# First group norm of an attention and convolution block: one channel tile at a time, fewer steps, another order of loads and first products

**Trace summary.** The page is one execution under the profiler, slowest core; times in us unless marked ns, Lnnn a source line. Parts: engine busy times, 40 slices in busy tenths (PEclk is TensorE's granted clock), DMA queues, the critical chain, the costliest instruction groups (busy, mean ns, idle before and its releaser), DMA issues.

```text
span 297.1 us, 3666 instructions; the slowest of 8 cores (295.1 to 297.1 us)
## 1 busy us (share of the span) xinstructions
PE 279.1 (94%) x1225; PEld 227.9 (77%) x1225; DVE 219.2 (74%) x359; ACT 171.1 (58%) x208; POOL 134.3 (45%) x122
## 2 busy tenths in 40 slices
PE   7798989999996999899999989999999999989994
PEld 5576868878885888688778868888888788767894
DVE  1998799888775667986888698689675949585153
ACT  1476667776674567675857667674544886123001
POOL 5493386855524354533743455363224496031001
PEclk9799999999999899999999999999999999999999
DMA  7970400050004000500311051032101010000034
GB/s 189 305 257 2 95 13 0 5 124 4 14 7 119 18 1 3 125 18 1 89 39 18 1 124 21 1 77 47 20 1 18 1 21 1 0 0 2 0 141 143
DMA packets 14371, 15.35 MB, mean 52 GB/s; under 512 B 7952, under 2 KB 8976, under 8 KB 14224
## 3 DMA queue, kind: packets, MB, share of 16 engines
q1 hardware_dynamic: 14080, 14.85, 20.3%
q10 hardware_dynamic: 272, 0.26, 0.3%
HBM read 7.41 MB, written 2.13 MB: 32 GB/s over the span
## 4 chain that ended last, share of the span: by engine, by line
PE 68%; DMA 12%; DVE 10%; SPq 3%; issue 3%; ACT 1%; DVEq 0%; ACTq 0%
PE ring L744 8%; PE ob L781 7%; PE ob L777 7%; PE ob L778 7%; PE st L755 7%; PE st L762 7%; DMA bounce<-rect 5%; DMA qa<-qs 5%; PE ring L277 4%; PE ring L278 4%; PE ring L279 4%; DMA x<-x 2%; SPq L358 2%; DVE pl L1013 1%; DVE kvql L1057 1%
## 5 line engine op out<-in xcount | busy, mean ns | idle before, releaser
L492 POOL TENSOR_TENSOR pl<-pf,ph 128x512 fp32r<-128x512 f32 x64 | 86.4, 1350 | 108.7 <-ACT ph L621 108.5
L1088 DVE TENSOR_REDUCE nmax<-ring 128x1 f32<-128x512 f32 x120 | 80.7, 684 | 22.4 <-PE ring L744 21.7
L621 ACT ACTIVATE ph<-st 128x1024 fp32r<-128x1024 f32 x64 | 65.7, 1027 | 45.5 <-PE ob L781 45.5
L618 ACT ACTIVATE pf<-st 128x1024 f32<-128x1024 f32 x64 | 65.8, 1028 | 17.3 <-PE st L762 13.7
L1013 DVE TENSOR_TENSOR pl<-pf,ph 128x512 fp32r<-128x512 f32 x64 | 63.2, 989 | 0.9 <-ACT ph L621 0.5
L744 PE MATMUL ring<-ka,qa 128*128 128x512 f32 x120 | 49.4, 415 | 6.7 <-DMA qa<-qs 6.0
L755 PE MATMUL st<-qa,ka 128*128 128x512 f32 x128 | 51.5, 402 | 0.0
L762 PE MATMUL st<-qb,kb 65*128 65x512 f32 x128 | 51.4, 401 | 0.0
L781 PE MATMUL ob<-pl,v 128*128 128x512 f32 x128 | 50.5, 394 | 0.4 <-DVE pl L1013 0.4
L777 PE MATMUL ob<-ph,v 128*128 128x512 f32 x128 | 50.8, 397 | 0.0
L778 PE MATMUL ob<-ph,v 128*128 128x512 f32 x128 | 50.3, 393 | 0.0
(11 more groups left out here) (198 smaller groups left out, 374.9 us busy)
## 6 DMA issues: line engine op xcount, KB each, us to landing
qa<-qs SPq DMA_DIRECT2D x28, 128.0 KB, 3.0
x<-x SPq DMA_DIRECT2D x4, 512.0 KB, 7.0
qb<-qs SPq DMA_DIRECT2D x14, 128.0 KB, 2.4
rbc<-bounce SPq DMA_DIRECT2D x14, 128.0 KB, 3.3
out<-x SPq DMA_DIRECT2D x7, 256.0 KB, 2.2
wo_raw<-out_w SPq DMA_DIRECT2D x1, 1024.0 KB, 16.9
pf<-query_w SPq DMA_DIRECT2D x1, 768.0 KB, 11.7
core_raw<-core_w SPq DMA_DIRECT2D x1, 576.0 KB, 13.9
```

The source lines that it names most:

```text
L492: pool.tensor_tensor(pl[:, g % 2, cols], pf[:, g % 2, cols], ph[:, g % 2, cols].bitcast(F32), ALU.subtract).then_inc(low_pool, 1)
L618: act.activation(pf[:, g % 2, :], scores, ACT.Exp).then_inc(exp_full, 1)
L621: act.activation(ph[:, g % 2, :], scores, ACT.Exp).then_inc(exp_hi, 1)
L1088: dve.tensor_reduce(nmax2[:, t, j:j + 1], ring_bank(item), AX.X, ALU.max, negate=True).then_inc(max_read, 1)
```

**Starting point.**

- median of 3 runs: 297.54 us (296.76 to 297.60)
- profiled execution: time, span of the slowest core: 298.85 us, 297.1 us
- spans of the eight cores: 295.1 to 297.1 us
- busy, share of the span: TensorE, VectorE, ScalarE, GpSimd: 94%, 74%, 58%, 45%
- chain that ended last, by engine: TensorE 68%, DMA 12%, VectorE 10%, issue 3%

**Task.**

```python
def _gn(v, G=32, eps=1e-5):                 # group norm: 512 channels in 32 groups of 16
    g = v.reshape(B_, G, C_ // G, H_, W_)
    m = jnp.mean(g, axis=(2, 3, 4), keepdims=True)
    s = jnp.var(g, axis=(2, 3, 4), keepdims=True)
    return ((g - m) / jnp.sqrt(s + eps)).reshape(v.shape)

# x: (8, 512, 32, 32), f32; n, m run over 1024 pixels, 8 heads of 64, one key and one value head
x = x + attention(_gn(x))    # q, k, v products, softmax over m, product with v, out projection
x = x + conv3x3(_gn(x))      # the weight in three factors: 512->128, 3x3 128->128, 128->512, + bias
```

**Change tried.**

- Both group norms go by single channel tiles. The sum of the means before the averaging product is gone: TensorE averages the four partial means of a tile, and VectorE sums the four results, which also gives the kept mean. A second averaging matrix `avg_var` carries the factor of the variance, and eps comes in as one more product (`avg_var` by `eps_part`), so that VectorE's `* -PARTS/N + eps` is gone.
- Loads: image tiles 0 and 1, half of the first weights, image tile 2, the two halves of tile 3 apart, the other half of the weights. `first_raw` shares memory with `core_raw` and is loaded later (s == 4).
- The centred second half of each tile, of which GpSimd takes the low part, is made by ScalarE and no longer by GpSimd, in two buffers in turn.
- First products: for each channel tile the three high x high products (queries, keys and values of both halves), then the three with the low weights, then the three with the low image. Before it was three passes per output.
- Warm-ups: 9 at the start, 2 beside each of the first two tiles' statistics, 1 before and 1 after each of their variances. Before: 12, 4, 4, 2.
- On VectorE the work of the four tiles is interleaved in another order, and the low part of the last quarter of the other heads' query weights comes after the low keys.

```diff
-            for c in range(CT):
-                load_x(c)
-            sp.dma_start(kvq_raw, kvq_w).then_inc(kvq_loaded, 16)
+            load_x(0, slice(0, HGT), slice(0, N), x_loaded[0])
+            load_x(1, slice(0, HGT), slice(0, N), x_loaded[1])
+            load_weights(0)
+            load_x(2, slice(0, HGT), slice(0, N), x_loaded[2])
+            load_x(3, slice(0, ROWS), half(0), x_loaded[3])
+            load_x(3, slice(ROWS, HGT), half(1), x_end_loaded)
+            load_weights(1)
...
@@ GpSimd @@
-            centre(n1, 0, centred)
-            inverse_deviation(n1, 0)
-            centred_low(n1, 0, centred)
-            centre(n1, 1, centred)
-            centred_low(n1, 1, centred)
-            inverse_deviation(n1, 1)
-            centre(n1, 2, centred)
-            centred_low(n1, 2, centred)
-            centre(n1, 3, centred)
-            centred_low(n1, 3, centred)
+            for c in range(CT):
+                inverse_deviation(n1, c)
+                centred_low(n1, c, centred[c % 2])
...
@@ ScalarE @@
+            def centred_full(c):
+                if c >= 2:
+                    act.wait_ge(n1.low_pool, c - 1)
+                act.activation(centred[c % 2], x1[:, c, half(1)], ACT.Identity, bias=n1.neg_mean[:, c:c + 1]
+                               ).then_inc(n1.centred_done, 1)
...
-            centred_high(n1, 0)
-            centred_high(n1, 1, (0,))
-            first_weights_high(0)
-            centred_high(n1, 1, (1,))
-            first_weights_high(1)
-            centred_high(n1, 2)
-            centred_high(n1, 3)
-            first_weights_high(2)
-            first_weights_high(3)
+            act.wait_ge(consts_ready, 3)
+            act.activation(avg_var[:], neg_avg[:], ACT.Copy, scale=-float(PARTS) / N).then_inc(avg_ready, 1)
+            for c in range(CT):
+                centred_high(n1, c)
+                if c < CT - 1:
+                    centred_full(c)
+                first_weights_high(c)
+            centred_full(CT - 1)
...
@@ TensorE @@
-            def group_mean(norm, b, bank):
-                t = norm.batches[b]
-                pe.wait_ge(norm.msum_done, b + 1)
-                pe.matmul(bank[:, 0:t.stop - t.start], neg_avg[:], norm.msum[:, t], start=True, stop=True
+            def group_mean(norm, c, bank):
+                pe.wait_ge(norm.stat_done, (c + 1) * HALVES)
+                pe.matmul(bank[:, 0:PARTS], neg_avg[:], norm.stats[:, c, :, 1], start=True, stop=True
                           ).then_inc(norm.mean_made, 1)
...
+            def variance_within(norm, c, bank):
+
+                pe.wait_ge(norm.stat_done, (c + 1) * HALVES)
+                pe.matmul(bank[:, 0:PARTS], avg_var[:], eps_part[:], start=True, stop=False)
+                pe.matmul(bank[:, 0:PARTS], avg_var[:], norm.stats[:, c, :, 2], start=False, stop=False)
+
+            def group_variance(norm, c, bank):
+                pe.wait_ge(norm.spread_done, c + 1)
+                pe.matmul(bank[:, 0:PARTS], avg_var[:], norm.spread[:, c, :], start=False, stop=True
                           ).then_inc(norm.var_made, 1)
...
+            def first_products(c):
+
+                banks = [(ring_bank(("queries", 0)), slice(P, 2 * P), 0), (kv_bank[0], slice(0, P), 0),
+                         (kv_bank[1], slice(0, P), 1)]
+                pe.wait_ge(n1.w_hi, c + 1)
+                pe.wait_ge(n1.high_done, 2 * c + 2)
+                for bank, cols, j in banks:
+                    pe.matmul(bank, kvqh[:, c, cols], xh[:, c, half(j)], start=(c == 0), stop=False)
+                if c > 0:
+                    first_variance(c + 1)
+                pe.wait_ge(n1.w_lo, c + 1)
+                for bank, cols, j in banks:
+                    pe.matmul(bank, kvql[:, c, cols], xh[:, c, half(j)], start=False, stop=False)
+                pe.wait_ge(n1.low_dve, c + 1)
+                for bank, cols, j in banks:
+                    if j == 1:
+                        pe.wait_ge(n1.low_pool, c + 1)
+                    mm = pe.matmul(bank, kvqh[:, c, cols], xl[:, c, half(j)], start=False, stop=(c == CT - 1))
+                    if c == CT - 1:
+                        mm.then_inc(ring_made if cols.start else kv_made, 1)
...
+            def first_mean(c):
+                if c >= CT:
+                    return
+                if c > 0:
+                    pe.wait_ge(n1.mean_kept, c)
+                group_mean(n1, c, ob[:, 0, :])
+                if c > 0:
+                    pe.wait_ge(n1.vsum_done, c)
+                variance_within(n1, c, ob[:, 1, :])
...
             pe.wait_ge(ones_ready, 1)
-            warm_up(WARM_BEFORE_MEAN[0], st_bank[3])
-            pe.wait_ge(consts_ready, 8)
-            group_mean(n1, 0, ob[:, 0, :])
-            variance_within(n1, 0, ob[:, 1, :])
-            warm_up(WARM_BEFORE_VARIANCE, st_bank[3])
-            group_variance(n1, 0, ob[:, 1, :])
-            warm_up(WARM_BEFORE_MEAN[1], st_bank[3])
...
-            warm_up(WARM_BEFORE_PRODUCTS, st_bank[3])
...
+            warm_up(WARM_BEFORE_TILE[0], st_bank[3])
+            pe.wait_ge(consts_ready, 3)
+            pe.wait_ge(avg_ready, 1)
+            for c in range(2):
+                pe.wait_ge(n1.stat_done, 2 * c + 1)
+                warm_up(WARM_BESIDE_STATISTICS, st_bank[3])
+                if c == 0:
+                    pe.wait_ge(consts_ready, 5)
+                first_mean(c)
+                warm_up(WARM_BESIDE_SPREAD, st_bank[3])
+                first_variance(c)
+                warm_up(WARM_BESIDE_SPREAD, st_bank[3])
+            pe.wait_ge(consts_ready, 9)
+            first_products(0)
+            for c in range(1, CT):
+                first_mean(c + 1)
+                first_products(c)
...
@@ VectorE @@
-            def mean_sum(norm, b):
-                t = norm.batches[b]
-                dve.wait_ge(norm.stat_done, t.stop * HALVES)
-                dve.tensor_reduce(norm.msum[:, t], norm.stats[:, t, :, 1], AX.X, ALU.add).then_inc(norm.msum_done, 1)
...
-                dve.wait_ge(norm.vsum_done, b + 1)
-                dve.tensor_scalar(norm.gvar[:, t], norm.vsum[:, t], -float(PARTS) / N, EPS, ALU.mult, ALU.add
-                                  ).then_inc(norm.var_kept, 1)
+            def mean_and_spread(norm, c, bank):
+
+                dve.wait_ge(norm.mean_made, c + 1)
+                dve.tensor_reduce(norm.neg_mean[:, c:c + 1], bank[:, 0:PARTS], AX.X, ALU.add).then_inc(norm.mean_kept, 1)
...
+            half_statistics(0, 0)
+            half_statistics(0, 1)
+            mean_and_spread(n1, 0, mean_bank)
+            half_statistics(1, 0)
+            variance(n1, 0, var_bank)
+            half_statistics(1, 1)
+            mean_and_spread(n1, 1, mean_bank)
+            centred_low(n1, 0)
+            first_weights_low(0)
+            variance(n1, 1, var_bank)
+            half_statistics(2, 0)
+            half_statistics(2, 1)
+            mean_and_spread(n1, 2, mean_bank)
+            first_weights_low(1)
+            half_statistics(3, 0)
+            centred_low(n1, 1)
+            variance(n1, 2, var_bank)
+            half_statistics(3, 1)
+            mean_and_spread(n1, 3, mean_bank)
+            first_weights_low(2)
+            centred_low(n1, 2)
+            variance(n1, 3, var_bank)
+            first_weights_low(3)
+            centred_low(n1, 3)
+            for c in range(CT - 1):
+                query_weights_low(c)
...
             lo(ka[KD:P, half(0)], kv_bank[0][0:KD, :], ka[0:KD, half(0)], k_lo)
+            query_weights_low(CT - 1)
...
-            mean_sum(n2, 3)
             scaled_low(n2, 2, w1l[:, 2, :], first_raw[:, 2, :], w1h[:, 2, :])
-            spreads(n2, 3, ring[:, 0, :])
+            mean_and_spread(n2, 3, ring[:, 0, :])
```

More of the change, by code:

```diff
@@ L51, in build_program @@
     STATS_AT = {(12, 3): 0, (13, 1): 1, (13, 3): 2, (14, 1): 3}
-    MSUM_AT = {(13, 1): 0, (14, 1): 1}
     MEAN_AT, SPREAD_AT = {(13, 2): 0, (14, 2): 1}, {(13, 2): 0, (14, 2): 1}
@@ L70, in build_program @@
     ADDED_BY_DVE = [n for n in range(RESULTS) if n not in ADDED_BY_POOL]
-    WARM_BEFORE_MEAN, WARM_BEFORE_VARIANCE, WARM_BEFORE_PRODUCTS = (12, 4), 4, 2
+    WARM_BEFORE_TILE, WARM_BESIDE_STATISTICS, WARM_BESIDE_SPREAD = (9, 0), 2, 1
     WARM_BEFORE_FIRST_FACTOR = 2
@@ L107, in build_program @@
         core_raw = sb("core_raw", [P, TAPS, P])
-        first_raw = sb("first_raw", [P, CT, P])
         ident = sb("ident", [P, P])
-        neg_avg = sb("neg_avg", [P, P])
+        neg_avg, avg_var = sb("neg_avg", [P, P]), sb("avg_var", [P, P])
+        eps_part = sb("eps_part", [P, PARTS])
         bias_col = sb("bias_col", [P, CT])
@@ L121, in build_program @@
         last_raw = onorm[:]
+        first_raw = core_raw[:, CT:2 * CT, :]
         v_full, q_full = rbc[:, 0, :].rearrange("p (m n) -> p m n", n=KD), rbc[:, 1, :]
         kv_full = osum[:].rearrange("p a b -> p (a b)")
-        centred = osum[:, 0, :]
+        centred = [osum[:, 0, :], osum[:, 1, :]]
```

(149 more changed lines are left out.)

2 lines of the change are left out of this document (removed).

**Predicted.** The prediction took VectorE to bound the kernel at the start, until the first largest-score product. Start +1.0 us, second norm +0.4 us within attention and -0.4 us at the end: sum +1.0 us, 298.5 us, range 296.0 to 299.8 us.

**Outcome.** Change in run time: +1.4%.

The changed kernel takes 301.73 us (median of 4 runs, 300.20 to 301.81) against 297.38 us before (median of 4), a ratio of 1.0144 with a 95% interval of 1.0107 to 1.0181: 4.3 us slower. The profiled execution took 300.20 us, its slowest core's span is 298.3 us. Of all the executions behind this document two (324.09 and 319.21 us), in which the four cores of one die had a mean granted clock of 0.82 to 0.91, are left out of every time and ratio.

A forecast was written before the change was run, and what follows sets the result against it.

The forecast's parts named there:

- +1.0 us at the start: Stage up to the first largest-score product: new VectorE idle time outweighs savings, so it ends 1.0 us later.
- nothing in sum for the second norm: Second norm: +0.4 us for eps products within attention against -0.4 us at the end.
- the one term that made the sum positive: First stage, up to the first largest-score product: claimed +1.0 us, the whole of the forecast sum.
- VectorE's added waits for TensorE: First stage: VectorE stands in three round trips to TensorE that other work used to fill, each some 0.6 us.
- The small terms of the start: First stage: some 3.3 us new VectorE idle time, against about 0.9 us of moved query weights and perhaps 1.4 us.
- The new round trips from VectorE to TensorE: First stage: three round trips, each some 0.6 us, 0.42 us from product to result plus hand-overs.
- the wait behind the last variance: First stage: VectorE waits for the 0.87 us power and one weight activation of about 0.45 us, about 1.5 us with hand-overs.
- new idle time: VectorE in the first stage: three round trips and the wait after the final variance, some 3.3 us.
- the rest of VectorE's work: First stage: perhaps 1.4 us saved by shorter small steps and less GpSimd work beside VectorE.
- The second norm's -0.4 us at the end: End of the second norm: the sum ahead of the mean, where TensorE idled 0.45 us, and one scaling go: -0.4 us.
- The +0.4 us that the prediction gave to the added products within attention: Second norm: the eps product adds about 0.2 us of TensorE per tile, +0.4 us for the two within attention.

**Why the prediction was wrong.**

The prediction was 298.5 us, from 296.0 to 299.8 us: +1.0 us at the start, where VectorE would wait for TensorE more often, and nothing in sum for the second norm. Measured were 301.73 us, outside the range. That the kernel became slower was forecast, but for another reason: the step that failed is the moved load, which the sum didn't hold, and the one term that made the sum positive had the wrong sign on cores at full clock. The direction was mostly luck, though VectorE's added waits for TensorE, on which that term rests, do grow on cores at half clock.

**The largest cause was not in the sum at all.** The change moves a 256 KB weight load (`first_raw`) from the start of the program to the middle (s == 4, near 90 us), where it is issued just ahead of the transfers that spread the next queries, on the same queue. The prediction priced the second norm's products and the start, and has no term for the load, whose data are needed only some 150 us later. With that load alone moved, the kernel before went from 297.37 to 301.06 us (ratio 1.0135); with it one sub-step later, where nothing urgent is queued behind it, the changed kernel's ratio fell from 1.0144 to 1.0051. The load delays the spread, TensorE has no other work and, with the load alone moved, waits 1.7 to 4.5 us on the eight cores (2.5 us in the mean, 1.5 us before), and on five of them the granted clock then stands at half, 1.2 GHz of 2.4, while the next products run (on two before). On core 7 3.50 us of waiting was followed by products every 0.43 us instead of 0.23 us. How the loss divides between the wait and the clock was not separated.

The Trainium skill, page "DMA: Bandwidth & Descriptors", section "Queues, rings and completion order", says that on each DMA engine descriptors are taken in ring order; by that a load issued first is begun ahead of what follows it. The trace fits that without showing the rings: on core 7 4.1 us to landing behind the load, 3.0 us without it. The Trainium skill's page "TensorE: Matmul & The Clock Gate", section "HAM oscillation — how this bites in real kernels", tells of DMA waits that leave TensorE throttled for the work behind them; the trace agrees on core 7, with 0.65 of granted clock over 96 to 100 us, where its 3.50 us wait ends, and 0.83 over the next 12 us.

**"Start: +1.0 us" was one number for what depends on the clock.** The stage ends with the first largest-score product, which the prediction read on one core of the kernel before (25.95 us), at full clock from about 14 us on. On the changed kernel's cores at full clock it came at 24.5 to 25.5 us, about 1 us earlier, so there the sign was wrong. On the cores that began their first products at half clock it came at 28.0 to 29.8 us, later than before (25.6 to 28.1 us). Half clock at that point is not new: in the profile before, five of the eight cores began their first products at it, and this stage ended for them at 26.6 us in the mean, as for the other three. New is that the statistics of tiles 2 and 3 stand between the products in TensorE's list, so that VectorE waits for products: 3.06 us for one mean at half clock, 0.68 us at full. With the load out of the way, going from 17 to 22 warm-up products brought all cores to full clock, this stage's end to 25.9 to 26.8 us and the ratio from 1.0051 to 0.9985, about 2 us. The loss here is that of the slowest cores: with the load out of the way the mean span of a core was 294.6 us with 17 warm-ups and 294.0 us with 22, and the slowest and the fastest core lay 5.5 and 2.0 us apart in the mean.

Which part of the new arrangement makes the start depend on the clock stays open. Moving only the statistics ahead in TensorE's list did not help (ratio 1.0142): the waits fell to 0.74 and 0.94 us, but all eight cores were at half clock in that profile, and the products themselves ended late. The kernel before, whose means stand ahead of all products, lost nothing even without any warm-ups (ratio 0.9996), with every core at half clock at the start.

The two causes together, as ratios to the kernel before:

| | 17 warm-ups | 22 warm-ups |
|---|---|---|
| load at s == 4 | 1.0144 | 1.0106 |
| load at s == 5 | 1.0051 | 0.9985 |

The load is worth 0.9 to 1.2% (2.8 to 3.6 us), the warm-ups 0.4 to 0.7% (1.1 to 2.0 us); that each looks larger where the other is mended is within the intervals of these ratios (0.3 to 0.4% either way).

**The small terms of the start were about right.** The new round trips from VectorE to TensorE, put at 0.6 us each, show 0.54 to 0.68 us of waiting at full clock, and the wait behind the last variance, put at 1.5 us, is 1.33 us: 3.1 us of new idle time on core 3, where 3.3 us were forecast. What the sum underrated is how much shorter the rest of VectorE's work became: the low weights of the four tiles take 1.93 us together on core 5, where they took 4.07 us before. Why they are shorter no run shows.

**The second norm's -0.4 us at the end was right.** The prediction took 0.4 us off because a sum on VectorE and a scaling go. From the second statistics of tile 2 to the first product of the 3x3 convolution, the chain of waits of core 4 goes from 12.78 us (272.06 - 259.28) before to 12.36 us (272.80 - 260.44) after, and the other cores agree (12.76 to 12.82 us before, 12.32 to 12.37 us after). Before:

```profile
259.28 0.69 DVE n_stats L1017
...
272.06 0.48 PE st L998
```

After:

```profile
260.44 0.70 DVE n_stats L1031
...
272.80 0.48 PE st L1012
```

and the last tile's mean product now begins straight behind its statistics, without the 0.45 us of idle time that it had (timeline of core 4, after):

```profile
265.91 0.69 DVE L1031 BATCH_NORM_STATS2 n_stats<-x 128x6 f32<-128x512 f32 x1
...
266.65 0.39 PE L664 MATMUL ring<-n_stats,neg_avg 128*128 128x4 f32 x2
```

The +0.4 us that the prediction gave to the added products within attention was not measured by itself; with the load and the warm-ups mended, the kernel takes 296.80 us, and all other parts together are within 0.5% of the kernel before.

**What to carry to other kernels.**

A load that is moved because its data are needed late still has a place in a queue: look at what is issued behind it, and put it where the queue has nothing that the busiest engine waits for. On eight cores the slowest one sets the time, so read the spans and the granted clock of every core, and price a stage at both levels of TensorE's clock. A chain that crosses TensorE between long products is exposed to that clock: here the same wait of VectorE was 0.68 us at full clock and 3.06 us at half.

**What the runs showed of the hardware that was not expected.**

- On core 4 of the changed kernel a wait of 2.48 us for one transfer was followed by products at half clock (0.82 of granted clock over 92 to 96 us, 0.76 over 96 to 100 us). The second of these stretches held 15 products, where 19 fit at full clock: the wait cost more than its own length. Waits of the same kind of 2.15 and 1.98 us on cores 0 and 1 were not followed by half clock, one of 1.82 us on core 5 was.
- The granted clock read 1.00 on stretches where products lasted as at half: core 7 of the changed kernel started a first product every 0.43 us at 13.05 to 14.33 us (three in 1.28 us) with 1.00 in the clock's column. The spacing of equal products shows the level there, the column doesn't.
- 22 or no warm-up products made no difference to the kernel before (296.97 us without them, ratio 0.9996), although without them every core began its first products at half clock.
